# The bias of two PSUM banks as a pair of 3-row matmuls on two row strips of TensorE

### What does this kernel compute?

```python
v_i = x[:, i_idx, :]
v_j = x[:, j_idx, :]
t = jnp.einsum('bpd,ped->bpe', v_i, W) + b[None, :, :]
return t * v_j
```

### Which lines change?

Only three rows of `ones` and of the bias are multiplied now. The bias rows stand twice, from partition 0 and from partition 64. The bias matmuls of a slot's two banks are issued one after the other, the first on rows 0 to 2 and the second on rows 64 to 66, ahead of the products of both banks. `ones` is filled with one memset, the two memsets that zeroed `bias_rows` are gone, and the bias is copied with six DMAs in place of three, issued behind the loads of x tiles 1 and 2 in place of ahead of them.

```diff
+    ROW_TILES = (0, 64)
...
-            sp.wait_ge(bias_zero, 2)
+            load_x(x_sb[1], 1).then_inc(x_in[1], 16)
+            load_x(x_next, 2).then_inc(next_in, 16)
             for part, done in enumerate((1, 3, 4)):
                 sp.wait_ge(b_split, done)
-                sp.dma_start(bias_rows[part:part + 1, :], b_parts[:, part, :]).then_inc(bias_in, 16)
-
-            load_x(x_sb[1], 1).then_inc(x_in[1], 16)
-            load_x(x_next, 2).then_inc(next_in, 16)
+                for row in ROW_TILES:
+                    sp.dma_start(bias_rows[row + part:row + part + 1, :], b_parts[:, part, :]).then_inc(bias_in, 16)
...
-            nc.gpsimd.memset(ones[:, :], 0.0).then_inc(ones_set, 1)
-            pool.wait_ge(ones_set, 1)
-            nc.gpsimd.memset(ones[0:3, :], 1.0).then_inc(ones_set, 1)
-            nc.gpsimd.memset(bias_rows[:, ZERO_AT:].bitcast(fp32), 0.0).then_inc(bias_zero, 1)
+            nc.gpsimd.memset(ones[:, :], 1.0).then_inc(ones_set, 1)
...
-            nc.vector.memset(bias_rows[:, 0:ZERO_AT].bitcast(fp32), 0.0).then_inc(bias_zero, 1)
...
+                for bank, row in zip(range(0, w, BANK), ROW_TILES):
+                    end = min(bank + BANK, w)
+                    nc.tensor.matmul(slot[s][:, bank:end], ones[row:row + 3, :],
+                                     bias_rows[row:row + 3, a0 + bank:a0 + end], start=True, stop=False)
                 for bank in range(0, w, BANK):
                     end = min(bank + BANK, w)
-                    nc.tensor.matmul(slot[s][:, bank:end], ones[:, :], bias_rows[:, a0 + bank:a0 + end],
-                                     start=True, stop=False)
                     for i in range(lo, hi):
...
                         if item[:3] == ("M", 0, -1):
-                            pe.wait_ge(bias_in, 3 * 16)
+                            pe.wait_ge(bias_in, len(ROW_TILES) * 3 * 16)
```

More of the change, by code:

```diff
@@ L187, in pairwise_bilinear_kernel @@
             assert all(find(FIRST, "X", p, off) > max(users) for p, (_, hi) in enumerate(PIECES) if hi * P > FULL - EG * P)
-        ZERO_AT = COLS // 2
         def t_buf(t, h, n):
@@ L212, in pairwise_bilinear_kernel @@
         warm_set = sem("warm_set")
-        bias_zero = sem("bias_zero")
         bias_in = sem("bias_in")
@@ L534, in _ @@
         def _(pe):
-            pe.wait_ge(ones_set, 2)
+            pe.wait_ge(ones_set, 1)
             pe.wait_ge(warm_set, 1)
```

### Where does the old version spend its time?

The page is one execution under the profiler, slowest core; times in us unless marked ns, Lnnn a source line. Parts: engine busy times, 40 slices in busy tenths (PEclk is TensorE's granted clock), DMA queues, the critical chain, the costliest instruction groups (busy, mean ns, idle before and its releaser), DMA issues.

```text
span 259.5 us, 5443 instructions
## 1 busy us (share of the span) xinstructions
PE 234.1 (90%) x1570; PEld 178.5 (69%) x1602; DVE 194.7 (75%) x306; ACT 155.7 (60%) x243; POOL 141.7 (55%) x190
## 2 busy tenths in 40 slices
PE   7999979998999999999999999999999999999600
PEld 2877768957677676868595867677776868695500
DVE  6876896869696968696887969696969686978500
ACT  3678676757565656657475657565656667572200
POOL 5128495662837474564636382737474664746610
PEclk9779999999999999999999999999999999999965
DMA  6816747899999999999999999999999999999970
GB/s 207 207 62 244 297 175 305 348 350 396 392 367 420 393 430 389 434 396 429 405 419 414 412 417 402 417 403 425 395 429 397 432 394 431 416 428 409 414 300 21
DMA packets 19132, 93.57 MB, mean 361 GB/s; under 512 B 2463, under 2 KB 3763, under 8 KB 15539
## 3 DMA queue, kind: packets, MB, share of 16 engines
q1 hardware_dynamic: 17133, 87.88, 84.6%
q10 hardware_dynamic: 1989, 5.58, 5.8%
HBM read 8.19 MB, written 85.20 MB: 360 GB/s over the span
## 4 chain that ended last, share of the span: by engine, by line
PE 62%; DVE 9%; issue 8%; ACT 7%; POOL 5%; ACTq 2%; DMA 2%; DVEq 0%; POOLq 0%
PE slot L582 24%; PE slot L566 21%; PE slot L576 16%; DVE x_parts L485 5%; ACT x_sb L432 5%; DVE out_sb L524 4%; POOL out_sb L374 3%; ACT x_parts L411 3%; ACTq L435 2%; DMA x_next<-in_r_x_dram 2%; POOL bias_rows L335 1%; POOL W_buf L340 1%; POOLq L149 0%; DVEq L521 0%; ACTq L410 0%
## 5 line engine op out<-in xcount | busy, mean ns | idle before, releaser
L374 POOL TENSOR_TENSOR out_sb<-t_sb,x_sb 128x320 f32<-128x320 f32 (+12 forms) x176 | 132.2, 779 | 99.5 <-ACT t_sb L453 96.7
L582 PE MATMUL slot<-W_stack,x_stack 128*128 128x512 f32 (+12 forms) x624 | 178.4, 401 | 0.0
L524 DVE TENSOR_TENSOR out_sb<-slot,x_sb 128x544 f32<-128x544 f32 (+11 forms) x224 | 147.4, 702 | 37.0 <-PE slot L582 32.7
L576 PE MATMUL slot<-bias_rows,ones 128*128 128x512 bf16 (+7 forms) x448 | 137.2, 319 | 0.4 <-DVE out_sb L524 0.2
L582 PEld LDWEIGHTS slot<-W_stack,x_stack 128*128 128x128 f32 x624 | 116.9, 200 | 2.1
L453 ACT ACTIVATE t_sb<-slot 128x576 f32<-128x576 f32 (+5 forms) x83 | 53.8, 649 | 48.6 <-PE slot L582 46.4
L576 PEld LDWEIGHTS slot<-bias_rows,ones 128*128 128x128 bf16 x480 | 46.4, 97 | 49.2 <-issue 41.8
L453 ACT ACTIVATE x_stack<-slot 128x896 fp32r<-128x896 f32 (+1 forms) x64 | 53.6, 837 | 25.6 <-PE slot L566 24.9
L566 PE MATMUL slot<-ident_r,x_parts 128*128 128x128 f32 x400 | 56.1, 278 | 7.4 <-DVE x_parts L485 7.3
L566 PEld LDWEIGHTS slot<-ident_r,x_parts 128*128 128x128 f32 x400 | 51.4, 194 | 9.1 <-DVE x_parts L485 6.6
L485 DVE TENSOR_TENSOR x_parts<-x_sb,x_parts 128x384 fp32r<-128x384 f32 (+1 forms) x60 | 38.5, 642 | 9.1 <-ACT x_parts L411 9.1
(11 more groups left out here) (24 smaller groups left out, 25.8 us busy)
## 6 DMA issues: line engine op xcount, KB each, us to landing
out_dram<-out_sb SPq DMA_DIRECT2D x14, 1392.0 KB, 10.4
out_dram<-out_sb SPq DMA_DIRECT2D x14, 1248.0 KB, 10.4
out_dram<-out_sb SPq DMA_DIRECT2D x14, 784.0 KB, 9.2
out_dram<-out_sb SPq DMA_DIRECT2D x14, 720.0 KB, 9.4
out_dram<-out_sb SPq DMA_DIRECT2D x16, 608.0 KB, 9.3
out_dram<-out_sb SPq DMA_DIRECT2D x16, 448.0 KB, 8.2
x_next<-in_r_x_dram ACTq DMA_DIRECT2D x13, 416.0 KB, 6.5
out_dram<-out_sb SPq DMA_DIRECT2D x2, 864.0 KB, 3.7
```

The lines of the kernel that those rows point to most:

```text
L374: last = nc.gpsimd.tensor_tensor(out_sb[own][:, a:a + w], t_sb[t_buf(t, h, n)][:, at:at + w], x_sb[own][:, i + 1:F, :].rearrange("p f d -> ...
L524: last = nc.vector.tensor_tensor(out_sb[own][:, a:a + w], slot[s][:, at:at + w], x_sb[own][:, i + 1:F, :].rearrange("p f d -> p (f d)"), A ...
L576: nc.tensor.matmul(slot[s][:, bank:end], ones[:, :], bias_rows[:, a0 + bank:a0 + end], start=True, stop=False)
L582: last = nc.tensor.matmul(slot[s][:, a:z], x_stack[own][:, i * P:(i + 1) * P], W_stack[:, a0 + a:a0 + z], start=False, stop=(z == end))
```

### What were the times without the change?

| what | value |
|---|---|
| time, median of 3 runs | 264.28 us (261.22 to 265.57) |
| the profiled execution's span | 259.5 us |
| PE busy | 234.1 us (90%) |
| DVE, ACT, POOL busy | 194.7, 155.7, 141.7 us |
| bias matmuls (L576) busy | 137.2 us x448, mean 319 ns |
| product matmuls (L582) busy | 178.4 us x624, mean 401 ns |
| written to and read from HBM | 85.20 MB, 8.19 MB |

### Faster or slower?

New time over old: 1.846, so slower.

The changed kernel took 484.55 us (median of 4 runs, 484.18 to 485.5) against 264.92 us before (4 runs, 261.22 to 267.52): a ratio of 1.846, 95% interval 1.834 to 1.858.

What follows compares the result with a forecast made beforehand. From some 50 us on the stores were taken to set the end, so only TensorE's earlier gains counted: 2.2 us saved, 1.5 lost and perhaps 0.5 of switching gave 264 us, no change, range 259 to 284 us.

Steps and rivals of the forecast that it cites:

- Strips against the whole array: Changing between strips and the whole array on TensorE: perhaps 0.5 us in all, as no large gap showed around eight 20-row transposes.
- strongest way to slower: Each strip change waits for matmuls in flight, 0.16 us, twice in each of 16 units: near 318 us; slower by over 2%, 0.32.
- The pairing: Second bank's bias runs beside the first's: at most 1.1 us saved a tile, 2.2 us of it in the first stage.
- The stores as a floor: In later tiles the store stream sets the end; a shorter TensorE there mostly turns into later landings.
- The late bias copies: At the start, six bias copies go out behind two loads: first bias matmul 1 to 2 us late.

### Why was the prediction wrong?

The forecast was 264 us, no change, with a range of 259 to 284 us; the kernel took 484.6 us.

**The main cause: with the bias matmuls on row strips in every unit, TensorE runs at its low clock for the whole kernel.** The granted clock is 0.50 from 13 us to the end, where the kernel before has 1.00 from 17 us until its last matmuls. Strips begun at 1.00, after a first stage on the whole array, brought the clock down after about 7 us, and the kernel took 448.3 us. Strips in only 4 of 16 units left it at 1.00, and that kernel took 264.9 us, beside 259.4 us of the kernel before on the same chip. The prediction had no term for the clock: every matmul time in its sum and in its rivals was read where the clock was 1.00 and carried over. That is the step that failed.

How much is the clock: seven neighbouring units take 4.78 us before, 5.85 us on strips at the full clock, 9.94 us on strips at the low clock. Of the 5.16 us that were added, 4.09 us (79%) are the clock and 1.07 us (21%) the strips themselves. Over the later stages a tile went from 13.9 to 28.2 us.

What about the strips does it is settled in part. It is not the number of rows (32 or 64 rows a strip: 484.3 and 484.5 us), not the pairing (both bias matmuls on one strip: 515.6 us, clock 0.51), not the order of issue (all units in that order, a quarter on strips: clock 0.97), not the wait for the bias copies at the start (1.4 us in place of 4.9: 482.8 us). Pauses can do it without strips: with two waits a unit on the whole array, 0.67 us lost a unit at the low clock, it stayed at 0.50. But one such wait, 0.30 us lost a unit at the full clock, left it high, where strips with 0.33 us brought it down. The two losses lie close, which hints at the strip matmuls themselves beyond their pauses. It is not shown: the strips lost more than the single wait at either clock (at the low one 0.41 us a unit against about 0.3), so the size of the pause may be all that counts. No run gave whole-array matmuls the strips' exact pause.

**Strips against the whole array: the cost was there, and it was mis-sized.** The prediction allowed perhaps 0.5 us in all for changing between strips and the whole array, because it saw no large gap around a run of eight 20-row transposes. The measured loss is 0.33 us a unit at the full clock (before: 4.78 us for 9,856 columns, 0.10 us a unit), so 0.23 us more in each of these seven units; all 16 units of a tile would lose 3.7 us more by that, an estimate. The old trace had about that much around the 20-row transposes, at a clock of 1.00. Their rows, beside those of transposes on 128 rows:

```profile
27.82 0.85 PE L566 MATMUL slot<-ident_r,x_parts 128*128 128x128 f32 x6 [0.34 <-DVE x_parts L485]
28.52 0.39 PE L576 MATMUL slot<-bias_rows,ones 128*128 128x512 bf16 x1
...
30.97 1.02 PE L566 MATMUL slot<-ident_r,W_buf 128*128 128x128 f32 x8
31.84 0.39 PE L576 MATMUL slot<-bias_rows,ones 128*128 128x512 bf16 x1
31.88 0.59 PE L582 MATMUL slot<-W_stack,x_stack 128*128 128x480 f32 x2
...
37.08 0.85 PE L566 MATMUL slot<-ident_r,x_parts 128*128 128x128 f32 x6 [1.52 <-DVE x_parts L485]
...
38.94 0.58 PE L582 MATMUL slot<-W_stack,x_stack 128*128 128x512 f32 x1
```

Six transposes ahead of the 20-row ones, which start at 37.87 us, take 0.79 us against 0.70, and from the first of the eight to the next product are 1.07 us against 0.91: 0.25 us in all, on one instance. It is no idle gap, so it shows only when starts are compared.

The prediction's strongest way to slower had the mechanism of this part: 0.16 us for each change, twice a unit, 0.32 us. That is the whole loss measured with strips; the addition to the old loss is 0.23 us. It stopped at 318 us, as it too kept the full clock. The Trainium skill says of this ("TensorEngine Tiling (Array Packing)", "Key Properties") that a change of tiling mode drains TensorE; the trace agrees in that each change costs time, with 0.11 us out of a strip and 0.30 us into one at the low clock.

**The pairing: the overlap was right.** 1.1 us a tile at the full clock was forecast for running the second bank's bias beside the first's. With both on one strip a tile took 30.2 us against 28.2, and seven units took 1.12 us more, all of the second banks' columns, at the low clock; half of the 2.0 us a tile, 1.0 us, is the estimate for the full clock. But even at the full clock the pair doesn't pay: 0.15 us a unit are lost on balance (5.85 less 4.78 us, over seven). With strips in four units of a tile, the tile took 14.3 us against 13.9.

**The stores as a floor: not tested.** The forecast was that a shorter TensorE would turn into later landings. TensorE became longer, the DMA share fell from 1.01 to 0.54, and the largest store landed after 4.7 us. That a share of 1.01 means that the stores set the time of a tile is not shown either: with strips in four units the share was still 1.01, at 400 GB/s, and the tile was 0.4 us longer.

**The late bias copies: a small term, a little larger than forecast.** The first bias matmul came at 15.37 us in place of 12.55 us, 2.8 us later, against 1 to 2 us. With the copies put first the kernel took 482.8 us, some 2 us less than 484.6.

### What carries over to other kernels?

A matmul on part of the array must be costed for what it may do to TensorE's clock as well as for its columns: here 1.1 us a tile was forecast to be had and 14.3 us were lost. Strip matmuls between whole-array matmuls, with a change in and out for each unit, were the bad case here; the same strips in a quarter of the units left the clock alone, and still gained nothing. When TensorE bounds a kernel, read its granted clock before its busy share, as 98% busy went with half the clock and with pauses that the busy time doesn't show. To learn what an edit costs without the clock, look at the first microseconds after a stage that had it high. To learn what a change of strip costs, compare starts with those of the same matmuls on the whole array, and do not look for an idle gap.

### What did the runs show of the hardware?

- The clock falls after a gap of TensorE in the kernel before too, near 10 us, and is back at 1.00 by 17 us, with bias and product matmuls on the whole array at work. With strips in every unit it never rose in over 450 us, though TensorE shows as busy for 454.6 of the 456 us from 14 to 470 us. A run of 23 whole-array transposes, 4.96 us long, did not raise it there.
- Waits on the whole array that stopped TensorE twice a unit kept it at 0.50 from 14 us to the end, and the time more than doubled, to 587.0 us; one wait a unit gave 305.2 us. The Trainium skill tells of small gaps between groups of matmuls that make the clock swing ("TensorE: Matmul & The Clock Gate", "A second HAM failure mode: psum-queue depth-cycling"). Here it did not swing but stayed at the low level.
- A matmul of 512 columns on 3, 32 or 64 rows takes the same time, 0.60 us at the low clock: the kernels with these strips took 484.6, 484.3 and 484.5 us.
- Going into a strip costs more than leaving it: 0.30 against 0.11 us at the low clock.
